# Two layer norms moved to the front of the setup, three weight conversions moved into layer 0

### What is the reference?

```python
x = x + _L0_xattn_ref(_layernorm(x), ctx_1024, ctx_1024, ...)   # 8 heads, gated, causal decay
x = x + _L0_ffn_ref(_layernorm(x), gate_w, w1, w2)              # 8 experts, top 2 of them
x = x + _L1_xattn_ref(_layernorm(x), ctx_1024, ctx_1024, w_q, w_k, w_v, w_o)  # softmax, 16 heads
x = x + _L1_ffn_ref(_layernorm(x), Win, bin_, W1, b1, W2, b2, Wout, bout)
```

### What was edited?

Group 0's layer norm moves to the front of the setup on VectorE, GpSimd and ScalarE, and group 1's to the first two slots of step -1. Group 0's and 1's places in the old slots fall away. GpSimd makes the head mask ahead of group 0's root and the two wide masks behind it; the counts waited for on `pool_set` are adapted. The three splits of the weights move from step -1 to steps 0, 1 and 2.

```diff
 # GpSimd
-            pool.wait_ge(blanked, 2)
-            (headmask8, wide_s, causal, headmask8, wide_s: affine_select)
...
+            pool.wait_ge(blanked, 2)
+            (headmask8, headmask8: affine_select)
+            rsqrt(0, 0)
+            (wide_s, causal, wide_s: affine_select)
...
+                    if t == -1 and k == 1:
+                        rsqrt(0, 1)
                     if 0 <= f < NG and k == 1:
                         masked_queries(f)
...
-                    if 0 <= n < NG and k == 5:
+                    if 2 <= n < NG and k == 5:
                         rsqrt(0, n)
 # ScalarE
+            normalise0(0)
             gate_weights()
...
                             softplus(f)
+                        if t == -1:
+                            normalise0(1)
...
-                        if 0 <= n < NG:
+                        if 2 <= n < NG:
                             normalise0(n)
...
-                    if t == -1 and k in (1, 3, 5):
-                        weights_high(k // 2)
+                    if 0 <= t < 3 and k == 2:
+                        weights_high(t)
 # VectorE
             v.memset(zeros, 0.0).then_inc(blanked, 1)
+            moments0(0)
             v.memset(scan1, 1.0)
...
-            dve.wait_ge(pool_set, 4)
+            dve.wait_ge(pool_set, 5)
...
+                    if t == -1 and k == 0:
+                        moments0(1)
                     if k == 4:
-                        if 0 <= n < NG:
+                        if 2 <= n < NG:
                             moments0(n)
...
-                    if t == -1 and k in (1, 3, 5):
-                        weights_low(k // 2)
+                    if 0 <= t < 3 and k == 7:
+                        weights_low(t)
```

More of the change, by code:

```diff
@@ L564, in rsqrt @@
                 gp.tensor_tensor(nb, nb, neg_one[:, 0:G], ALU.mult).then_inc(ln_rstd[i].sem, 1)
+            pool.wait_ge(blanked, 2)
+            gp.affine_select(out=headmask8, in_=headmask8, compare_op=ALU.is_ge, fill=0.0, base=0,
+                             pattern=[[-D0, H0]], channel_multiplier=1).then_inc(pool_set, 1)
+            pool.wait_ge(pool_set, 3)
+            gp.affine_select(out=headmask8, in_=headmask8, compare_op=ALU.is_ge, fill=0.0,
+                             base=D0 - 1, pattern=[[D0, H0]], channel_multiplier=-1)
+            rsqrt(0, 0)
+            gp.affine_select(out=wide_s.rearrange("p (m i) -> p m i", m=64), in_=wide_s.rearrange("p (m i) -> p m i", m=64),
+                             compare_op=ALU.not_equal, fill=1.0, base=0, pattern=[[-1, 64], [0, 16]],
+                             channel_multiplier=1).then_inc(pool_set, 1)
+            gp.affine_select(out=causal[:], in_=causal[:], compare_op=ALU.is_ge, fill=-BIG, base=0,
+                             pattern=[[1, P]], channel_multiplier=-1)
+            pool.wait_ge(pool_set, 4)
+            gp.affine_select(out=wide_s.rearrange("p (m i) -> p m i", m=64), in_=wide_s.rearrange("p (m i) -> p m i", m=64),
+                             compare_op=ALU.not_equal, fill=1.0, base=-64, pattern=[[-1, 64], [0, 16]],
+                             channel_multiplier=1).then_inc(pool_set, 1)
             def masked_queries(g):
@@ L1425, in _ @@
                         choose(q, 0)
-                    if t == -1 and k in (1, 3, 5):
-                        weights_low(k // 2)
+                    if 0 <= t < 3 and k == 7:
+                        weights_low(t)
                     if t == -1 and k == 5:
-                        dve.wait_ge(pool_set, 5)
+                        dve.wait_ge(pool_set, 6)
                         v.tensor_copy(count[0], region0)
```

### Where does the old version spend its time?

One profiled execution on the slowest core, in us unless ns is written; L12 is line 12 of the kernel. 1 busy time (PEld: TensorE's weight loads), 2 busy tenths in 40 slices (PEclk: granted clock), 3 DMA queues, 4 the chain that ended last, 5 costly groups with the idle time before them and its releaser, 6 DMA issues.

```text
span 923.1 us, 18830 instructions
## 1 busy us (share of the span) xinstructions
PE 836.6 (91%) x6221; PEld 605.6 (66%) x6221; DVE 609.1 (66%) x1531; ACT 582.0 (63%) x1868; POOL 458.2 (50%) x503
## 2 busy tenths in 40 slices
PE   2699998998469979999889999999999999999996
PEld 1354554443257768887667777777777777777774
DVE  3436878676867656655666767667676677666774
ACT  3455665663247756676655677776867768677664
POOL 3224566656532234563665646366474564743341
PEclk9997776575569989999999999999999999999999
DMA  6201011100148445552100000010100101000000
GB/s 174 98 19 47 19 44 33 32 18 21 29 127 248 132 119 185 170 168 87 49 8 18 5 12 14 4 41 5 32 16 5 38 7 30 18 2 13 1 13 23
DMA packets 51520, 49.03 MB, mean 53 GB/s; under 512 B 8272, under 2 KB 37984, under 8 KB 51424
## 3 DMA queue, kind: packets, MB, share of 16 engines
q1 hardware_dynamic: 47328, 39.44, 14.3%
q0 software_dynamic: 4096, 8.40, 3.1%
HBM read 31.04 MB, written 16.78 MB: 52 GB/s over the span
## 4 chain that ended last, share of the span: by engine, by line
PE 72%; DVE 9%; issue 8%; POOL 7%; ACT 2%; DMA 1%; SPq 0%; DVEq 0%; ACTq 0%; POOLq 0%
PE bank L1685 11%; PE bank L1679 7%; PE pair L1949 7%; PE bank L2024 7%; PE bank L1681 6%; PE bank L1680 6%; PE bank L2039 5%; PE bank L1739 2%; PE pair L1749 2%; PE pair L1679 2%; PE pair L1681 2%; PE pair L1680 2%; DVE fzone L1537 2%; PE bank L1998 2%; POOL routed L599 2%
## 5 line engine op out<-in xcount | busy, mean ns | idle before, releaser
L1034 ACT ACTIVATE fzone<-pair,fzone 128x128 f32<-128x128 f32 x512 | 181.9, 383 | 83.1 <-DVE fzone L1522 83.1
L688 POOL TENSOR_TENSOR fzone<-fzone 128x512 f32<-128x512 f32 x128 | 133.1, 1041 | 144.5 <-DVE fzone L1527 143.7
L1685 PE MATMUL bank<-ident,fzone 128*128 128x128 f32 x884 | 147.2, 292 | 31.9 <-ACT fzone L763 18.4
L1685 PEld LDWEIGHTS bank<-ident,fzone 128*128 128x128 f32 x884 | 109.0, 149 | 70.5 <-issue 25.1
L599 POOL DMA_INDIRECT routed<-fzone,idx x64 | 65.7, 1027 | 99.0 <-issue 91.4
L1034 ACT ACTIVATION_READ_ACCUMULATOR fzone<-pair,fzone 128x1 f32 x512 | 114.3, 223 | 0.0
L1532 DVE COPY fzone<-bank 128x512 f32<-128x512 f32 x128 | 88.4, 691 | 28.5 <-PE bank L1685 27.7
L1471 DVE SCALAR_TENSOR_TENSOR rzone<-bank,rzone 128x512 fp32r<-128x512 f32 x92 | 63.4, 691 | 47.3 <-ACT rzone L945 46.6
L1522 DVE TENSOR_REDUCE fzone<-pair 128x4 f32<-128x512 f32 x128 | 82.4, 685 | 16.9 <-PE pair L1949 16.7
L658 POOL DMA_INDIRECT fzone<-yout,gidx x64 | 62.9, 983 | 59.8 <-issue 42.7
L1211 DVE TENSOR_TENSOR fzone<-pair,fzone 128x512 f32<-128x512 f32 x64 | 44.2, 690 | 65.2 <-ACT fzone L822 41.5
(11 more groups left out here) (303 smaller groups left out, 1849.9 us busy)
## 6 DMA issues: line engine op xcount, KB each, us to landing
fzone<-in_L_ffn_w_dram SPq DMA_DIRECT2D x46, 256.0 KB, 2.9
fzone<-routed SPq DMA_DIRECT2D x23, 256.0 KB, 3.9
yout<-fzone SPq DMA_DIRECT2D x23, 256.0 KB, 4.1
routed<-fzone SPq DMA_DIRECT2D x17, 256.0 KB, 3.2
fzone<-in_ctx_dram SPq DMA_DIRECT2D x16, 256.0 KB, 3.0
fzone<-in_x_dram SPq DMA_DIRECT2D x8, 256.0 KB, 2.9
out_dram<-fzone SPq DMA_DIRECT2D x7, 256.0 KB, 2.4
routed<-fzone,idx POOLq DMA_INDIRECT x64, 2.3
```

The lines of the kernel that those rows point to most:

```text
L688: gp.tensor_tensor(pr[Q % 4], pr[Q % 4], pm[Q % 4][:, 2, :].unsqueeze(2).to_broadcast([P, HQ, P]), ALU.mult).then_inc(p_ready.sem, 1)
L1034: last = sc.activation(pr[Q % 4][:, c, :], ABANK[i][:, P * c:P * c + P], ACT.Exp, bias=m[:, 0, c:c + 1], accum_out=m[:, 1, c:c + 1])
L1685: last = pe.transpose(dst[:, P * b:P * b + P], src[:, b, :], ident[:])
```

### How long did it take before?

| | |
|---|---|
| median of 3 runs | 918.62 us (916.11 to 919.49) |
| profiled execution | 924.86 us, span 923.1 us |
| TensorE (PE) busy | 836.6 us, 91% of the span |
| VectorE (DVE) busy | 609.1 us, 66% |
| ScalarE (ACT) busy | 582.0 us, 63% |
| GpSimd (POOL) busy | 458.2 us, 50% |
| TensorE busy in 0:30 us | 7.54 us |
| TensorE busy in 30:70 us | 38.04 us |

### Faster or slower?

Faster: a run takes 1.5% less time than it did.

| | before | after |
|---|---|---|
| median, first measurement | 919.06 us (4 runs) | 909.34 us (903.77 to 917.86, 4 runs) |
| ratio | | 0.9854, interval 0.981 to 0.9897 |
| median, measured again | 920.87 us (31 runs) | 911.12 us (906.04 to 918.72, 10 runs) |
| ratio | | 0.9897, interval 0.9856 to 0.9938 |
| profiled execution | 924.86 us, span 923.1 us | 906.61 us, span 904.7 us |

By the second, from more runs, the gain is 0.0103 x 920.87 = 9.5 us (5.7 to 13.3).

The account below looks back on a forecast made before the run. The prediction took a chain across the engines, with none saturated, to bound the first 33 us. Its sum was 918.6 - 9.5 (earlier start) + 1.5 (conversions) = 910.6 us, range 906.5 to 916.0.

Parts of the forecast that it names:

- A chain across the engines sets the first 33 us: Before the first decay product at 32.79 us: nothing is saturated; a chain crossing the engines fills the first 33 us.
- The start 9.5 us earlier: End of the opening chain: first decay product at about 23.3 us instead of 32.79, 9.5 us earlier.
- The conversions cost 1.5 us in layer 0: Groups 0 to 2, where TensorE sets the pace: of the three conversions' 6.8 us most hides, 1.5 us counted.
- What the start gains stays: From the first decay product on: TensorE is nearly always busy, so whatever the earlier start gains should stay.
- The clock as a risk on the slow side only: TensorE's lower clock comes one stretch sooner, costing 4.5 us; part of the slower case of 920.4 us.

### Why was the prediction near, and where it failed?

The main cause of the measured gain is the earlier start of layer 0: TensorE's first decay product, which opens group 0's work on the decay matrix, came at 21.70 instead of 32.79 us, 11.1 us earlier. With the layer norms moved alone it came 6.0 us earlier and the kernel took 913.33 us (ratio 0.9929); with the conversions moved alone 5.0 us earlier, 916.79 us (ratio 0.9989, an interval that holds 1). The two starts add up to that of the whole, which in the larger sample took 911.12 against 920.87 us, ratio 0.9897 (0.9856 to 0.9938). TensorE's clock in layer 0 moves the time by as much from one execution to the next; a comparison of medians with the clock high at both starts, four runs each, came to 3.6 us and did not part the two causes. The traces do: in eight executions of six variants of the kernel, the time from the first decay product to the last fell from 206.3 us with 37.6 us of it at the higher clock to 189.4 us with 74.1 us, whatever the start, and the time behind it stayed within 685.6 to 689.9 us. So in these traces nothing but the clock gave the earlier start back.

*A chain across the engines sets the first 33 us: right.* No engine was saturated there; VectorE was busy 14.2 of 32.8 us. Taking two pieces out of the chain's way moved its end.

*The start 9.5 us earlier: mis-sized, it was 11.1 us.* This is the term of the sum that failed. The prediction put the copy of the turned tokens at 12.4 us and the rows on GpSimd at 21.2 us; they came at 11.28 and 19.71 us. VectorE's fold (sum) of the gate weights was delayed not by 1.6 us but by 0.8 us (5.69 to 6.45). The statistics pushed VectorE's queue back by 1.3 us, but its copy of the identity then took 0.18 instead of 0.77 us, as these lines show, first of the kernel before, then of the changed one:

```profile
4.90 0.77 DVE L1374 COPY fzone<-ident 8x128 f32<-8x128 f32 x1
...
5.69 0.27 DVE L1379 TENSOR_TENSOR fzone<-fzone 64x128 f32<-64x128 f32 x1
```

```profile
6.21 0.18 DVE L1384 COPY fzone<-ident 8x128 f32<-8x128 f32 x1
```

Before, GpSimd's wide mask (1.51 us from 4.09) ran beside that copy, and in the changed kernel it came only at 7.08; that the mask had drawn the copy out is not shown. The stretch from the turned tokens to the rows on GpSimd was shorter too, 8.4 instead of 8.8 us.

*The conversions cost 1.5 us in layer 0: neither confirmed nor refuted.* Median time less start gives what follows the start: 888.1 us before and 886.5 us with the norms alone, where layer 0 holds no conversion; 889.0 us with the conversions alone and 889.4 us with the whole change, where it does. The two pairs differ by about 1.9 us, but each kernel's runs scatter over more than 12 us. No instruction is seen to wait for a conversion in the changed kernel's trace. At nearly the same time at the higher clock (61.4 and 60.4 us) layer 0 took 192.9 us from its first decay product to its last with the conversions alone moved into it, and 192.2 us in the kernel before with TensorE kept busy ahead of it; by these two traces the cost is estimated at about 1 us or less.

*What the start gains stays: about right, within that scatter.* The larger sample gained 9.5 us (5.7 to 13.3) of the 11.1 us.

*The clock as a risk on the slow side only: wrong.* The prediction read a granted clock of 1.00 up to 70 us and allowed for an earlier fall. In the kernel before, the same product took 791 ns until 62.5 us and 496 ns from 64.5 us, so TensorE worked at the lower level for the first 30.7 us of layer 0. That left something to win as well. The changed kernel's first trace, where the clock rose 5.3 us after the start, had group 0 done in 18.1 instead of 24.7 us; in a second execution of the same program it rose after 55.8 us, group 0 took 24.6 us, and the span was 916.8 instead of 904.7 us. With TensorE merely kept busy ahead of layer 0, and the start only 0.5 us earlier, the kernel before took 5.4 us less (ratio 0.9941). The Trainium skill, "TensorE: Matmul & The Clock Gate", Part 1, says that the engine's default state is throttled and that activity releases it. The trace agrees on the start, 791 ns before the rise and 496 ns behind it; activity alone did not release it here, as group 0 ran at the lower level with TensorE busy 24.70 of 24.70 us, and the measurement decides.

So the prediction of 910.6 us fits the larger sample (911.12 us), but the first ratio, 905.6 us, lies under its range. That the fit is so close is partly luck: the prediction counted from 918.6 us, and the kernel before took 920.87 us in that sample, so that the gain was 9.5 us and not the forecast 8.0. Of the distance of 5.0 us to the first ratio, 1.6 us are the start. The rest lies within what the clock moves between executions of one program, which the range of 906.5 to 916.0 us did not allow for on the fast side; it is not shown for those runs one by one.

### What carries over to other kernels?

At the head of a kernel, follow one chain through all engines and ask of each instruction in a queue whether the first product needs it; work that is first used much later belongs into a stage where that engine has room. When two traces differ by more than the change can explain, compare the length of one and the same product in both before looking for a cause, and take a second trace of the same program.

### What did the runs show of the hardware?

The granted clock reads 1.00 in stretches where the products run at the lower level: up to 63.5 us before (791 ns each), up to 77 us in the second trace of the changed kernel. In both the first clock record of the trace is the rise itself, and the column shows 1.00 ahead of it; where it reads 0.50 (146 to 193 us before) the same product takes 791 ns too. Ahead of the first record the lengths of the products are the witness. The Trainium skill's page "TensorE: Matmul & The Clock Gate", Part 1, warns that such clock events have been seen to be unreliable and wants them cross-checked. In this trace the check bears the recorded rise out, with 791 ns before 63.5 us and 496 ns behind it, and refutes only the 1.00 ahead of it. The clock stayed low in group 0 before, with TensorE busy 24.70 of 24.70 us, and in the second trace of the changed kernel, with 24.60 of 24.60 us.

A conversion on VectorE and a GpSimd operation beside it can hold each other up. GpSimd's spreading took 2.98 us beside the last conversion with the norms moved alone, 1.90 us without one; before, its power (for the reciprocal root) took 2.14 us beside one and 1.03 us in the changed kernel's setup; in layer 0 one conversion took 2.11 instead of 1.22 us beside a GpSimd addition. The Trainium skill, "SBUF — State Buffer", section on the two separate sides, has the two engines share a port pair as an exclusive lock, where whoever starts first blocks the other for a whole instruction. The trace agrees in two of the three: the spreading began 0.01 us behind its conversion and took nearly 1.22 + 1.90 us, and the conversion in layer 0 began 0.06 us behind the addition. The power began 0.04 us ahead of its conversion by the profile and yet was the one drawn out; there the measurement decides.
